# Eight instead of six states of the third chunk summed by TensorE, with the scaled blocks kept in the result buffers

## What was changed

`PART`, the number of states of chunk 2 that TensorE sums, goes from 6 to 8, which also puts the step of `add_sum` for that chunk 8 steps later (`DV_PART`). The scaled blocks are written to `ysb`, the buffer of the tiles' results, and no longer to `xt`, the buffer of the tiles' rows. The loads of the first two tiles' rows therefore no longer wait until the sums of chunk 2 are done.

```diff
-        EARLY, PART, HALF, AC_SCALE, PE_SUM, DV_SUM = 2, 6, 2, 5, 7, 3
+        EARLY, PART, HALF, AC_SCALE, PE_SUM, DV_SUM = 2, 8, 2, 5, 7, 3
         DV_PART = PART * TB + 6
@@ load_rows
                 elif g >= XTR:
                     full(sp, "xT", g - XTR)
-                else:
-                    full(sp, "y", EARLY, g)
@@ scale
-                nc.scalar.activation(xt[:, t], hT[q % HTR][:], ACT.Copy, scale=ct[:, c % 2, t, n:n + 1]).then_inc(S["scaled"], 1)
+                nc.scalar.activation(ysb[:, t], hT[q % HTR][:], ACT.Copy, scale=ct[:, c % 2, t, n:n + 1]).then_inc(S["scaled"], 1)
@@ add_up
-                last = nc.tensor.matmul(ring_bank("y", c, t)[:], ident[:], xt[:, t], start=n == 0, stop=n == states(c) - 1)
+                last = nc.tensor.matmul(ring_bank("y", c, t)[:], ident[:], ysb[:, t], start=n == 0, stop=n == states(c) - 1)
```

## What the kernel has to compute

```python
h = dA_t * h + dBu_t                       # for each token, 512 channels x 16 states
y_t = jnp.einsum('bdn,bn->bd', h, C_t)     # sum over the states, weighted by C
x = x + _L0_attn_ref(_layernorm(x), ...)   # y + u * D
x = x + _L0_ffn_ref(_layernorm(x), ...)    # top 2 of 8 experts, ragged_dot, gelu, ragged_dot
```

## The kernel as it stood

| | before |
|---|---|
| time, median of 3 (lowest to highest) | 1423.49 us (1423.46 to 1424.77) |
| profiled execution, its time | 1425.42 us |
| profiled execution, its span | 1423.7 us |
| mean granted TensorE clock | 0.968 |
| busy: TensorE | 1272.0 us (89%) |
| busy: VectorE | 1163.8 us (82%) |
| busy: GpSimd | 997.0 us (70%) |
| busy: ScalarE | 924.6 us (65%) |

### One profiled run, no edit

One profiled execution on the slowest core, in us unless ns is written; L12 is line 12 of the kernel. 1 busy time (PEld: TensorE's weight loads), 2 busy tenths in 40 slices (PEclk: granted clock), 3 DMA queues, 4 the chain that ended last, 5 costly groups with the idle time before them and its releaser, 6 DMA issues. The chain is left out here.

```text
span 1423.7 us, 26014 instructions
## 1 busy us (share of the span) xinstructions
PE 1272.0 (89%) x8278; PEld 974.3 (68%) x8278; DVE 1163.8 (82%) x1866; ACT 924.6 (65%) x1549; POOL 997.0 (70%) x890
## 2 busy tenths in 40 slices
PE   4588679667999999999999999999989979999996
PEld 2345345436778777867786778778767768878874
DVE  2998998899999999999999999999998635455450
ACT  4778678755896789578957895778554423333332
POOL 5998979877997899799969996999681511111111
PEclk9899899878999999999999999999999989999998
DMA  3111131236687888888878887878886999999995
GB/s 97 63 37 55 58 113 32 83 107 207 224 280 251 284 275 286 250 277 283 282 251 281 274 283 258 277 243 290 284 279 202 330 348 348 351 345 356 342 342 130
DMA packets 153480, 333.06 MB, mean 234 GB/s; under 512 B 32448, under 2 KB 32960, under 8 KB 153344
## 3 DMA queue, kind: packets, MB, share of 16 engines
q1 hardware_dynamic: 137280, 293.31, 59.3%
q0 software_dynamic: 16064, 38.09, 11.7%
HBM read 284.36 MB, written 47.00 MB: 233 GB/s over the span
## 5 line engine op out<-in xcount | busy, mean ns | idle before, releaser
L633 POOL TENSOR_TENSOR dbu<-du,brep 128x512 f32<-128x512 f32 x512 | 673.8, 1478 | 70.5 <-DVE h L1008 54.8
L1008 DVE TENSOR_TENSOR_SCAN h<-bank,state,dbu 128x512 f32<-128x512 f32 x512 | 647.4, 1274 | 41.9 <-ACT bank L846 40.0
L1348 PEld LDWEIGHTS bank<-xT,w_gu 128*128 128x128 f32 x4544 | 535.6, 193 | 46.5 <-issue 46.5
L1348 PE MATMUL bank<-xT,w_gu 128*128 128x128 f32 x4544 | 553.4, 276 | 7.6 <-issue 7.6
L846 ACT ACTIVATE bank<-delta,a_neg 128x512 f32<-128x512 f32 x512 | 350.8, 687 | 240.7 <-DVE h L1008 238.5
L1282 PEld LDWEIGHTS bank<-ident,h 128*128 128x128 f32 x2048 | 244.0, 146 | 238.0 <-DVE x L1024 96.7
L1282 PE MATMUL bank<-ident,h 128*128 128x128 f32 x2048 | 325.6, 285 | 89.6 <-DVE x L1024 66.0
L1024 DVE SCALAR_TENSOR_TENSOR x<-bank,ct,x 128x512 f32<-128x512 f32 x440 | 320.2, 728 | 11.4 <-PE bank L1282 10.7
L662 POOL DMA_INDIRECT out<-ysb,aux x71 | 112.4, 1583 | 249.5 <-ACT ysb L907 206.2
L1361 PE MATMUL bank<-w_down,act 128*128 128x512 f32 x432 | 208.1, 594 | 1.5 <-issue 0.8
L1130 DVE TENSOR_TENSOR act<-act,bank 128x512 f32<-128x512 f32 x71 | 48.4, 681 | 143.3 <-PE bank L1348 143.3
(11 more groups left out here) (156 smaller groups left out, 967.2 us busy)
## 6 DMA issues: line engine op xcount, KB each, us to landing
w_gu<-expert_weights SPq DMA_DIRECT2D x71, 2048.0 KB, 9.6
w_down<-expert_weights SPq DMA_DIRECT2D x108, 512.0 KB, 8.5
brep<-b_rows SPq DMA_DIRECT2D x127, 256.0 KB, 6.3
xt<-sorted_rows SPq DMA_DIRECT2D x71, 256.0 KB, 7.2
delta<-expert_weights SPq DMA_DIRECT2D x34, 512.0 KB, 10.9
x_in<-x SPq DMA_DIRECT2D x8, 1024.0 KB, 5.8
out<-x SPq DMA_DIRECT2D x8, 1024.0 KB, 12.8
aux<-sorted_rows SPq DMA_DIRECT2D x142, 0.5 KB, 6.1
```

The lines of the kernel that those rows point to most:

```text
L633: gp.tensor_tensor(dbu[:, st % BR], du[:, c % 2, k], brep[:, m % BRR], ALU.mult).then_inc(S["dbu_ready"], 1)
L1008: V.tensor_tensor_scan(h[:, m % HG, k], da[st % DAR][:], dbu[:, st % BR], state[:, n, k:k + 1], ALU.mult, ALU.add).then_inc(S["scan_done"], 1)
L1348: last = nc.tensor.matmul(ring_bank(what, g)[:, j * P:(j + 1) * P], w_gu[:, g % 2, k, half * H + j * P:half * H + (j + 1) * P], xT[:, g % ...
```

## Timing with the edit

The kernel needs nearly the same time, 0.19% more.

| | before | after |
|---|---|---|
| time, median of 18 (lowest to highest) | 1424.12 us (1422.53 to 1424.93) | 1426.91 us (1425.57 to 1429.08) |
| profiled execution, its time | 1425.42 us | 1429.08 us |
| profiled execution, its span | 1423.7 us | 1427.3 us |
| mean granted TensorE clock | 0.968 | 0.964 |

The changed kernel takes 1.0019 of the time of before (95% interval 1.0012 to 1.0026): it is 2.8 us slower. The forecast was no change, 1423.2 us; the median lies 0.9 us above its range.

What follows compares the result with a forecast made beforehand. VectorE was taken to set the pace until TensorE's stop for the first tile's rows; behind it 0.5 us gained and up to 1 us given back made a wash, 1423.2 us, range 1420.4 to 1426.0.

Steps and rivals of the forecast that it cites:

- no change: Whole kernel: 1423.2 us, within 0.2% of before, given a chance of 0.75.
- The frame of it: Steps 158 to 167: TensorE's stop for first-tile rows ends at 333.53 us; VectorE idles 2.34 us; savings ahead are swallowed.
- up to 1 us given back: Behind the stop: TensorE gets two of four sums, 1.3 us, part in slack, against VectorE's gain of 0.5 us.
- VectorE's head start behind the stop: VectorE restarts at least one accumulation earlier and skips a scan it can do while waiting, about 1.3 to 2.0 us.
- room: Steps 158 to 167: ScalarE, busy 8.95 of 20 us, can take four added scalings, 2.7 us.
- The sums on TensorE: Four added sums at 0.65 us, 2.6 us in all; two of them behind the stop, 1.3 us.
- some slack: Behind the stop: TensorE is nearly full, but its remaining slack takes part of the two sums' 1.3 us.
- The final additions: VectorE's two final additions, 2 x 0.69 = 1.4 us, move from ahead of the stop to behind it.
- What was ahead of the stop: The first two dropped accumulations on VectorE, 1.5 us, lie ahead of the stop and are swallowed.
- The slower case: TensorE sets the end and carries all four sums at clock 0.74: 1426.8 us; slower by over 0.2% had chance 0.12.

Runs made afterwards that it cites:

- that run: The changed kernel (eight states), with the first tile's 128 rows loaded from the input in `load_rows` instead of from the scattered rows: 1425.01 us, ratio to before 1.0005.

## Looking back

### Why the forecast of no change was wrong

The forecast was 1423.2 us and no change; measured were 1426.91 against 1424.12 us. The ratio of 1.0019 is just inside the 0.2% that the forecast called no change, but that is luck: the loss is clear of the noise, and it comes from steps that the forecast had wrong. The frame of it held: TensorE stops for the rows of the first tile, the change does not move the end of that stop, and what is saved ahead of it is swallowed. (The forecast gives 333.53 us as the time at which TensorE stops; that is where the stop ends, after 3.11 us.) What lies behind the stop was sized wrongly: the forecast had VectorE 0.5 us ahead there and up to 1 us given back, the trace has it 2.3 us late.

**Main cause.** VectorE's scan is 2.9 us ahead shortly before the stop (step 162), waits for rows that come when they came before, and runs on behind the stop (step 165) with 0.2 us of that left. The two final additions and half of the added sums now stand behind the stop, where VectorE has no slack. They set the scan back by 2.5 us between its steps 166 and 168: 1.7 us for the additions with the gaps around them, 0.8 us for a wait of VectorE for TensorE. With the work of both left out the kernel took 1425.27 us, 0.4 us above before. With the first tile's rows loaded at the start of the program, so that there is no stop, eight states take 1420.60 us and six states 1422.00 us: the same move costs nothing then, and by the medians it gains. With the buffers changed and six states kept, the kernel took 1425.05 us against 1424.88 us of before: the buffers are not the cause.

**The step that failed: VectorE's head start behind the stop.** The forecast let VectorE do a scan while it waited and restart one accumulation earlier, for a head start of 1.3 to 2.0 us. VectorE did both, and 0.2 us came of it: the scan of step 165 came at 338.17 us against 338.04 us, with 0.32 us between the two executions to be taken off. In the three runs with work left out and the stop kept, it is 0.2 to 0.3 us as well. Two waits took the rest. The accumulation at which VectorE restarts needs the second block that TensorE transposes behind the stop, no longer the first, so it starts at 336.75 us; in the kernel before, the same accumulation starts at 337.39 us, so 1.0 us of the head start is left there, corrected. Then the scan waits 0.67 us for ScalarE. The forecast looked at ScalarE only as busy time, 8.95 of 20 us, and called that room. But ScalarE works in its program's order: the scaling that waits 6.39 us for TensorE stands ahead of the copy of the first tile's transposed rows, a copy of `u` and the decay that the scan needs. This share is read from the traces; no run moved the scaling behind the decay.

**The sums on TensorE were sized at half.** The forecast took 0.65 us a sum, the mean of one instruction; a sum is two (144 instructions for 72 sums). The two behind the stop took 1.57 and 1.02 us, 2.6 us instead of the 1.3 us forecast, and VectorE had to wait 0.79 us for TensorE in step 166, where the forecast had counted on some slack.

**The final additions were nearly right.** 1.4 us were forecast; the two took 0.69 us each, at 342.93 and 345.55 us, and with the gaps around them they set the scan back by 1.7 us. The forecast's own sum was generous here: 1.3 to 2.0 less 1.4 us is anything from -0.1 to 0.6 us, and it took 0.5. With only the additions left out the kernel was 1.0 us above before, with only the sums left out 1.8 us. That is 1.8 and 1.0 us of the loss, near the 1.7 and 0.8 us of the trace, but each with an interval of about 1.3 us to either side, so how the loss divides between the two stays open.

**What was ahead of the stop.** The forecast counted two accumulations there, 1.5 us. At step 162 that is right: with the two final additions, which moved away, they make 2 x 0.73 + 2 x 0.69 = 2.84 us of the 2.9 us. The third of the four also lay ahead of VectorE's wait, at 331.28 us before, and is swallowed too. With the third and the fourth gone, the scans of steps 162 to 164 run back to back, but VectorE only comes to its wait the sooner.

**The slower case hit the time by luck.** The forecast's way to a slower kernel, 1426.8 us, is nearly the measured time, but for another reason: all four sums at the low clock. Two of the four took 1.02 us each in time in which TensorE was idle ahead of the stop. And the price was too low by its own numbers: four sums of 0.65 us at a clock of 0.74 make 3.5 us, or 1427.0 us.

### What to carry to other kernels

Before work is moved off a busy engine, look for the next point where the engines wait for one transfer: what is saved ahead of it is lost unless the transfer moves too, and work that the move pushes past that point is paid in full. An engine that has idle time can still be the wrong place for new work, if the new instruction waits on a stopped engine and stands ahead of what others need. And count instructions for each operation before a mean time from a profile is used as a price.

### What the runs showed of the hardware that was not expected

TensorE's clock behind the stop came back at different times in different executions. In the kernel before it was already 0.50 from 328 to 330 us, ahead of the stop; in the changed kernel it was still 1.00 then and 0.58 from 330 to 335 us, having fallen while TensorE stood. Between 335 and 340 us it was 0.78 before, 0.74 after, 0.67 with the buffers alone changed, 0.63 with the additions cut, 0.50 with the sums cut and 0.96 with both cut; from 345 to 350 us it was 1.00 in all of them. With the sums cut the first tile's first 16 matmuls fell into the low clock and took 3.76 us, against 1.95 us in the changed kernel; with both cut the clock is nearly full in the same 5 us. Windows of the run with both cut (columns as above):

```profile
330.00:335.00 5.00, 2.28 (x11) 2.29 (x12) 0.00 (x0) 0.28 (x1) 1.85 (x2) 0.50 0.53 122
335.00:340.00 5.00, 4.74 (x37) 4.34 (x36) 3.75 (x4) 3.88 (x8) 0.52 (x1) 0.96 0.92 299
```

The Trainium skill, page "TensorE: Matmul & The Clock Gate", part 1 (The HAM clock gate), says that the clock has two levels and that the moment at which it rises differs from run to run of one kernel. The traces agree as far as they go: the kernel before and the one with the buffers alone changed do the same work, and had 0.78 and 0.67 in the same 5 us; no two traces are of one and the same kernel.

A load of 256 KB took 17.2 us right behind 4 MB of weights, and the two other loads of rows between 300 and 340 us of that run took 2.9 us. In the kernel before the same stretch, with its 4 MB of weights, moves 382 GB/s, and falls to 71 GB/s just before the first tile's rows are asked for at 330.76 us:

```profile
314.00:328.00 14.00, 9.32 (x43) 6.41 (x42) 13.79 (x16) 7.38 (x14) 13.20 (x13) 0.74 1.01 382
328.00:330.00 2.00, 1.52 (x7) 1.55 (x8) 2.00 (x3) 1.37 (x3) 2.00 (x2) 0.50 0.18 71
```

The Trainium skill, page "DMA: Bandwidth & Descriptors", section "Issuing engines are not separate DMA queues", says that transfers share the same 16 DMA engines whichever engine started them. The trace fits that: the engines' share is 1.01 until 328 us and 0.18 behind it, and the load of rows, which waits for GpSimd's scatters, is issued only then. That the scatters end late because of the weights is not shown; whether they would end earlier with the weights loaded later was not tried.
